# Three of layer 1's four product chunks in float32r passes, and side work moved by one to three pairs

## Chip, cores and metric

One NeuronCore of one Trainium2 chip runs the whole kernel. The metric is the device time of one execution in microseconds (us), lower is better; a comparison of two kernels goes by medians of several executions.

## What is computed

A recommendation model for 1024 samples. For each sample, 32 table rows of 32 floats are gathered (e: 32 fields x 32 features). Two layers of a compressed interaction network follow; each multiplies every field of the input with every row of the previous layer, feature by feature, and applies a filter:

```python
z = jnp.einsum('bhd,bmd->bhmd', x0, prev)   # every pair of fields
cur = relu(jnp.einsum('bpd,pn->bnd', z.reshape(b, h * m, d), W))
# layer 1: prev = x0, 32*32 pairs -> 128 rows; layer 2: 32*128 pairs -> 128 rows
```

The sums over the features of both layers' outputs, with 16 dense features, go through a tower 272 -> 512 -> 256 -> 1 with relu. All is float32; products must be nearly exact, so that a float32r matmul, which is quick but rounds its operands, is done as three passes over high and low parts.

## The kernel before, in words

The work is cut into T = 64 **tiles**: block b of 128 samples (8 blocks) times a group of 4 features (8 per block, TPB). A tile t has 16 **pairs** (`at` = 0 to 15). For each pair TensorE computes two groups of layer 2, an a group into a_bank and a d group into d_bank, three matmuls of 128x128 by 512 each: L827 (high by high), L828 (w1l), L829 (p_lo). There are three banks of either kind in turn, so group n+3 may start when group n has been read. ScalarE scales the a bank into `scaled` (L432, four instructions of 128 columns), VectorE multiplies the d bank and adds `scaled` into `mixed` (L691, four instructions), GpSimd adds up `mixed` (L337: two `pair` adds and one `a_sum` for every four pairs, then two more sums for the tile) and gathers rows for later blocks (L333, through tile 52).

Beside the pairs of tile t, the **side work** prepares layer 1 of tile t+1 and some of t+2. Its places are constants at the top of the file (L45 to L54): a number is the pair behind which an engine does the step in its own queue.

- Layer 1's products are four chunks k = 0 to 3 of 128 rows by 512 columns and a stack of squares. `products` (L590, the operation is L610) multiplies on VectorE. A chunk in PLAIN is one float32 matmul on TensorE (L809, shown as two instructions). A chunk in SPLIT is rounded by ScalarE (`high_part`, L407, L412), the rest is taken by VectorE (`low_product`, L612, L616), and TensorE makes three float32r matmuls (L813, L814, L815).
- `square` (ScalarE, L414) and `stack_low` (VectorE, L619) make the stack, used by L818.
- L1_AT says behind which pair TensorE adds which chunk into l1_bank (L868, `layer1` L801). After the stack, ScalarE writes p_hi (`layer1_out`, P_AT), VectorE p_lo (`low_part`, P_LO_AT) and the sum of layer 1 (`sum_layer1`, SUM1_AT). The next tile's matmuls wait for p_hi and p_lo (L841, L842).
- l1_bank and x_bank are one PSUM bank each. Between layer 1's result and the next layer 1, l1_bank holds the product of chunk 0 until its low part is taken; x_bank holds the base that all products are made from (`base`, BASE_AT) and then, in place, the product of chunk 3.
- VectorE adds the tile before to layer 2's sum behind pair SUM2_AT (`sum_layer2`, L655, operation L663 or L660), from two operands in SBUF, and folds the sums of a block in the tiles with t % 8 = 0 (FOLD2_AT, L670 and L674) and 1 (FOLD1_AT, L647 to L653).
- In the seven tiles with t % 8 = 5 (TURN_TILE) that have a next block, TensorE transposes half of it into l1_bank behind pair TURN_AT[0], after waiting for z_lo_ready (L863), and the other half into x_bank behind TURN_AT[1] (L785). ScalarE copies them out one pair later (`turn_out`, L381), and `layer1` waits for that (L804). SyncE writes them to DRAM and loads the rolled copies of a tile into xb (`load`, L288) when stack_low two tiles before it is done.

Every engine runs its queue in order, and semaphores are the only order between engines. Before tile 0 the same steps are done once for tiles 0 and 1 from PSUM banks that are still free (spread_bank). After tile 63 comes the tower.

Of the kernel before, what the change touches and what calls it, by code (L numbers as in the profile page):

```python
# [22 lines left out]
F32 = mybir.dt.float32  # L23
# [18 lines left out]
FIRST_BANK = 2  # L42
PAIRS = DG * HALF

SPLIT = (0, 3)  # L45
PLAIN = (1, 2)
Z0_AT, HI0_AT, LO0_AT = 13, 15, 15
Z_AT, HI3_AT, LO3_AT, SQUARE_AT, STACK_AT = (0, 2, 3), 5, 5, (7, 8), 8
L1_AT = {6: 0, 7: 1, 8: 2, 9: 3, 10: 4}
P_AT, P_LO_AT, SUM1_AT, BASE_AT, SUM2_AT = 11, 11, 12, 13, 9  # L50
FOLD1_AT, FOLD2_AT = (6, 7), (10, 14)
TURN_TILE, TURN_AT = TPB - 3, (2, 11)
KEEP_AT = (1, 2, 4, 10)
GATHERED_FIRST = 46  # L54
EARLY = 22
# [13 lines left out]
def build_cin_tower(nc, dense_t, ids, tables, w0_pairs, w0_swapped, w0_last, w1, wt1, bt1, wt2, bt2, wt3, out):  # L69
    ctx = ExitStack()  # L70
    with ctx:
# [20 lines left out]
        z = sb("z", [P, len(PLAIN), C])  # L92
        z_hi = sb("z_hi", [P, len(SPLIT), C], F32R)
        z_lo = sb("z_lo", [P, len(SPLIT), C], F32R)
        rolled_base = sb("rolled_base", [P, 2, C])
        z_stack = sb("z_stack", [3 * F, 2, C], F32R)
        p_hi = sb("p_hi", [P, 2, C], F32R)
        p_lo = sb("p_lo", [P, 2, C], F32R)
# [265 lines left out]
        def _(act):  # L364
# [42 lines left out]
            def high_part(t, k):  # L407

                act.wait_ge(z_ready, CHUNKS * t + k + 1)
                wait(act, l1_done, t)  # L410
                place = spread_bank[k] if t == 0 else l1_bank[:, :] if k == 0 else x_bank[:, :]
                nc.scalar.activation(z_hi[:, SPLIT.index(k), :], place, ACT.Copy).then_inc(z_hi_ready, 1)  # L412

            def square(t, step):  # L414

# [8 lines left out]
            def tile(t):  # L424
                act.wait_ge(e_ready, kept(t))
                for at in range(PAIRS):
                    j, g, n = at // HALF, at % HALF, group_no(t, at)
                    act.wait_ge(a_done, n + 1)
                    wait(act, d_added, n + 1 - 2 * HALF)
                    for h in range(HG):  # L430
                        field = j * F + 2 * HG * g + h
                        last = nc.scalar.activation(scaled[:, at % (2 * HALF), h * N:(h + 1) * N],  # L432
                                                    a_bank[bank_no(t, at)][:, h, :], ACT.Copy,
                                                    scale=e_ring[:, t % (2 * TPB), field:field + 1])
                    last.then_inc(a_scaled, 1)
                    if t == 0 and at in KEEP_AT[1:]:
                        keep_scalars(0, KEEP_AT.index(at))
                    if t // TPB + 1 < BT:
                        b = t // TPB + 1
                        if t % TPB == TURN_TILE and at == TURN_AT[0] + 1:  # L440
                            turn_out(b, 0, l1_bank[:, :])
                        if t % TPB == TURN_TILE and at == TURN_AT[1] + 1:
                            turn_out(b, 1, x_bank[:, :])
                        if t % TPB == TURN_TILE + 1 and at in KEEP_AT:
                            keep_scalars(b, KEEP_AT.index(at))
                    if t + 1 < T:
                        if at == HI3_AT:
                            high_part(t + 1, 3)
                        if at in SQUARE_AT:
                            square(t + 1, SQUARE_AT.index(at))  # L450
                        if at == P_AT:
                            layer1_out(t + 1)
                    if t + 2 < T:
                        if at == BASE_AT:
                            base(t + 2)
                        if at == HI0_AT:
                            high_part(t + 2, 0)
                    if t + 2 >= T and at in SPLIT_HIGH_AT[t % 2]:
                        split_high((t % 2) * len(SPLIT_HIGH_AT[0]) + SPLIT_HIGH_AT[t % 2].index(at))
                    if t + 1 == T and at == FEATURES2_AT - 1:  # L460
                        features2_high(0)
# [99 lines left out]
        def _(dve):  # L561
# [28 lines left out]
            def products(t, k):  # L590
# [8 lines left out]
                if k in PLAIN:  # L599
                    wait(dve, l1_done, t)  # L600
                    to = z[:, PLAIN.index(k), :]
                elif t == 0:
                    to = spread_bank[k]
                elif k == 0:
                    dve.wait_ge(sum1_added, t)
                    to = l1_bank[:, :]
                else:
                    dve.wait_ge(z_ready, CHUNKS * t + k)
                    to = x_bank[:, :]
                nc.vector.tensor_tensor(to, one, other, ALU.mult).then_inc(z_ready, 1)  # L610

            def low_product(t, k):  # L612

                dve.wait_ge(z_hi_ready, len(SPLIT) * t + SPLIT.index(k) + 1)
                place = spread_bank[k] if t == 0 else l1_bank[:, :] if k == 0 else x_bank[:, :]
                nc.vector.tensor_tensor(z_lo[:, SPLIT.index(k), :], place, z_hi[:, SPLIT.index(k), :].bitcast(F32),  # L616
                                        ALU.subtract).then_inc(z_lo_ready, 1)

            def stack_low(t):  # L619
# [57 lines left out]
            def tile(t):  # L677
                dve.wait_ge(e_ready, kept(t))
                for at in range(PAIRS):
# [14 lines left out]
                            op0=ALU.mult, op1=ALU.add)  # L694
                    last.then_inc(d_added, 1)

                    if t == 0 and at == 0:
                        low_product(1, 0)
                    if t + 1 < T:
                        if at in Z_AT and t > 0:  # L700
                            products(t + 1, Z_AT.index(at) + 1)
                        if at == LO3_AT:
                            low_product(t + 1, 3)
                        if at == STACK_AT:
                            stack_low(t + 1)
                        if at == P_LO_AT:
# [3 lines left out]
                    if t + 2 < T:  # L710
                        if at == Z0_AT:
                            products(t + 2, 0)
                        if at == LO0_AT:
                            low_product(t + 2, 0)
                    if t + 2 >= T and at in SPLIT_LOW_AT[t % 2]:
                        split_low((t % 2) * len(SPLIT_LOW_AT[0]) + SPLIT_LOW_AT[t % 2].index(at))
                    if t + 1 == T and at == FEATURES2_AT:
# [62 lines left out]
        def _(pe):  # L780
# [59 lines left out]
            def tile(t):  # L840
                pe.wait_ge(p_ready, t + 1)  # L841
                pe.wait_ge(p_lo_ready, t + 1)  # L842
                for at in range(PAIRS):
# [15 lines left out]
                    if t // TPB + 1 < BT and t % TPB == TURN_TILE:  # L859
                        b = t // TPB + 1  # L860
                        if at == TURN_AT[0]:
                            pe.wait_ge(gathered[b % 2], all_gathered(b))
                            pe.wait_ge(z_lo_ready, len(SPLIT) * (t + 1) + 1)  # L863
                            transposes(b, 0, l1_bank[:, :])
                        if at == TURN_AT[1]:
                            pe.wait_ge(stack_ready, t + 2)
# [104 lines left out]
```

## Time and profile before

| | us |
|---|---|
| median of 3 executions | 1720.62 |
| lowest and highest | 1718.74, 1721.94 |
| the profiled execution, its own time | 1721.52 |
| span of the profiled execution | 1719.5 |
| TensorE matmul busy | 1663.9 (97%) |
| VectorE busy | 1546.8 (90%) |
| GpSimd busy | 1496.5 (87%) |
| ScalarE busy | 1407.3 (82%) |

The span is from the first to the last instruction that the profiler recorded; the time of the same execution is 2.0 us more. In the rows PE is TensorE, PEld its weight loads, DVE VectorE, ACT ScalarE, POOL GpSimd. A row of the timeline is: start us, duration us, engine, line, operation, output<-inputs, shapes, how many were merged (x8 of L691 are two pairs), and in brackets the engine's idle time before it with what ended it. A matmul is shown with 0.39 us, but the next one starts 0.227 us after it: matmuls overlap in the array, so starts are compared, not durations.

### The profile page before, as it was taken

What the parts mean: (1) busy time and instruction counts of PE and PEld (TensorE: products, weight loads), DVE (VectorE), ACT (ScalarE), POOL (GpSimd) and SP (SyncE); (2) the same over time, 40 slices, a digit from 0 to 9 for tenths busy, and PEclk for the clock granted to TensorE, in tenths of its full rate; (3) what the DMA queues carried; (4) which work ended last, traced back from release to release, by engine and by line L of the source; (5) the groups of instructions that cost most, each with busy time, mean ns of one, the idle gap of its engine ahead of it and who ended that gap; (6) DMA issues with size and microseconds to landing.
All of it is one profiled execution on the core that took longest, in us unless ns stands there. A gap on an engine that the chain in (4) does not pass through costs nothing.

```text
span 1719.5 us, 28370 instructions
## 1 busy us (share of the span) xinstructions
PE 1663.9 (97%) x7072; PEld 1315.5 (77%) x7072; DVE 1546.8 (90%) x4820; ACT 1407.3 (82%) x4605; POOL 1496.5 (87%) x1158
## 2 busy tenths in 40 slices
PE   0999999999999999999999999999999999999998
PEld 0777877877877877787777787787787778778775
DVE  2799989999999999999999999999999999999894
ACT  4788888888878888888888888888888888888894
POOL 7799998999989989999989999999998997787782
PEclk9999999999999999999999999999999999999999
DMA  3311221212211121111221122121211112111100
GB/s 76 80 48 58 55 74 53 65 49 67 65 51 48 65 74 48 60 62 37 83 65 47 52 61 74 47 64 58 64 60 58 49 55 80 45 49 62 58 1 1
DMA packets 66945, 97.52 MB, mean 57 GB/s; under 512 B 8602, under 2 KB 25530, under 8 KB 66779
## 3 DMA queue, kind: packets, MB, share of 16 engines
q1 hardware_dynamic: 58586, 91.49, 15.3%
q0 software_dynamic: 8192, 4.21, 2.9%
q8 instruction: 56, 0.92, 0.2%
q14 instruction: 111, 0.90, 0.1%
HBM read 89.38 MB, written 6.30 MB: 56 GB/s over the span
## 4 chain that ended last, share of the span: by engine, by line
PE 95%; POOL 2%; ACT 2%; issue 1%; DVE 0%; DMA 0%; DVEq 0%; ACTq 0%
PE d_bank L827 14%; PE a_bank L827 13%; PE a_bank L828 13%; PE a_bank L829 13%; PE d_bank L829 13%; PE d_bank L828 13%; PE l_bank L809 6%; POOL landing L333 2%; PE l_bank L813 2%; PE l_bank L814 2%; PE l_bank L815 2%; PE l_bank L818 1%; ACT scaled L432 1%; PE a_bank L921 1%; PE a_bank L910 0%
## 5 line engine op out<-in xcount | busy, mean ns | idle before, releaser
L432 ACT ACTIVATE scaled<-a_bank,e_ring 128x128 f32<-128x128 f32 x4096 | 1168.5, 380 | 242.2 <-PE a_bank L829 235.2
L691 DVE SCALAR_TENSOR_TENSOR mixed<-d_bank,e_ring,scaled 128x128 f32<-128x128 f32 x4096 | 1128.6, 346 | 108.8 <-ACT scaled L432 106.0
L337 POOL TENSOR_TENSOR pair<-mixed 128x512 f32<-128x512 f32 x512 | 660.3, 1304 | 121.6 <-DVE mixed L691 106.8
L827 PE MATMUL a_bank<-w1h,p_hi 128*128 128x512 f32 x1024 | 452.2, 442 | 0.0
L827 PE MATMUL d_bank<-w1h,p_hi 128*128 128x512 f32 x1024 | 402.3, 393 | 4.2 <-DVE mixed L691 4.2
L828 PE MATMUL a_bank<-w1l,p_hi 128*128 128x512 f32 x1024 | 399.8, 390 | 0.0
L829 PE MATMUL a_bank<-w1h,p_lo 128*128 128x512 f32 x1024 | 399.7, 390 | 0.0
L829 PE MATMUL d_bank<-w1h,p_lo 128*128 128x512 f32 x1024 | 399.2, 390 | 0.0
L828 PE MATMUL d_bank<-w1l,p_hi 128*128 128x512 f32 x1024 | 398.9, 390 | 0.0
L337 POOL TENSOR_TENSOR a_sum<-pair 128x512 f32<-128x512 f32 x256 | 343.3, 1341 | 20.1
L333 POOL DMA_INDIRECT landing<-in_tbl,ids_all x256 | 254.4, 994 | 46.8 <-issue 14.9
L828 PEld LDWEIGHTS a_bank<-w1l,p_hi 128*128 128x128 f32 x1024 | 192.6, 188 | 65.2 <-issue 30.3
L827 PEld LDWEIGHTS a_bank<-w1h,p_hi 128*128 128x128 f32 x1024 | 192.4, 188 | 64.9 <-issue 30.4
L827 PEld LDWEIGHTS d_bank<-w1h,p_hi 128*128 128x128 f32 x1024 | 192.2, 188 | 58.2 <-DVE mixed L691 18.1
L829 PEld LDWEIGHTS a_bank<-w1h,p_lo 128*128 128x128 f32 x1024 | 192.1, 188 | 41.8
L829 PEld LDWEIGHTS d_bank<-w1h,p_lo 128*128 128x128 f32 x1024 | 192.2, 188 | 40.3
L828 PEld LDWEIGHTS d_bank<-w1l,p_hi 128*128 128x128 f32 x1024 | 192.2, 188 | 39.5
L337 POOL TENSOR_TENSOR a_sum<-a_sum 128x1024 f32<-128x1024 f32 x64 | 154.8, 2418 | 1.9
L809 PE MATMUL l_bank<-z,w 128*128 128x512 f32 x256 | 130.7, 592 | 0.7 <-issue 0.7
L337 POOL TENSOR_TENSOR a_part<-a_sum 128x512 f32<-128x512 f32 x64 | 83.1, 1298 | 5.0
L610 DVE TENSOR_TENSOR z<-x_bank,xb 128x512 f32<-128x512 f32 x124 | 85.1, 687 | 0.0
L663 DVE SCALAR_TENSOR_TENSOR sum<-a_part,sum 128x512 f32<-128x512 f32 x56 | 65.9, 1177 | 0.0
(135 smaller groups left out, 1092.7 us busy)
## 6 DMA issues: line engine op xcount, KB each, us to landing
xb<-x_rows SPq DMA_DIRECT2D x310, 256.0 KB
landing<-in_tbl,ids_all POOLq DMA_INDIRECT x256, 3.1
x_rows<-x_t SPq DMA_DIRECT2D x32, 128.0 KB
x_rows<-x_t SPq DMA_DIRECT2D x32, 64.0 KB
landing<-in_wt SPq DMA_DIRECT2D x1, 512.0 KB, 6.4
e_ring<-in_wt SPq DMA_DIRECT2D x1, 512.0 KB, 11.3
mixed<-in_w_pairs SPq DMA_DIRECT2D x1, 256.0 KB, 3.3
mixed<-in_w_swapped SPq DMA_DIRECT2D x1, 256.0 KB, 2.9
```

The lines of the kernel that those rows point to most:

```text
L333: nc.gpsimd.indirect_dma_start(landing[b % 2][:, f, :], None, tables[f], bass.IndirectOffsetOnAxis(ap=ids_all[:, b, f:f + 1], axis=0)).the ...
L337: nc.gpsimd.tensor_tensor(out_, in0, in1, ALU.add).then_inc(pool_summed, 1)
L432: last = nc.scalar.activation(scaled[:, at % (2 * HALF), h * N:(h + 1) * N], a_bank[bank_no(t, at)][:, h, :], ACT.Copy, scale=e_ring[:, t ...
L610: nc.vector.tensor_tensor(to, one, other, ALU.mult).then_inc(z_ready, 1)
L663: nc.vector.scalar_tensor_tensor(out=sum2[:, :], in0=new, scalar=0.0, in1=sum2[:, :], op0=ALU.max, op1=ALU.add).then_inc(combined, 1)
L691: last = nc.vector.scalar_tensor_tensor(out=mixed[:, slot, cols], in0=d_bank[bank_no(t, at)][:, h, :], scalar=e_ring[:, t % (2 * TPB), fie ...
L809: nc.tensor.matmul(l1_bank[:, :], w0[:, i, :], z[:, i, :], start=first, stop=False)
L813: nc.tensor.matmul(l1_bank[:, :], w0h[:, i, :], z_hi[:, i, :], start=first, stop=False)
L814: nc.tensor.matmul(l1_bank[:, :], w0l[:, i, :], z_hi[:, i, :], start=False, stop=False)
L827: nc.tensor.matmul(o, p_hi[:, par, cols], hi, start=True, stop=False)
L828: nc.tensor.matmul(o, p_hi[:, par, cols], lo, start=False, stop=False)
L829: return nc.tensor.matmul(o, p_lo[:, par, cols], hi, start=False, stop=True)
```

## The change

Chunk 1 moves from PLAIN to SPLIT. It gets a high and a low part, and its product goes into l1_bank, where chunk 0's has been, when chunk 0's low part is taken (`product_place`; for tile 1 it stays in xb). Chunk 0's high and low parts move from pair 15 to pair 0 of the next tile; the products from pairs 13, 0, 2, 3 to 14, 1, 2, 4; the parts of chunk 3 from 5 to 6; the squares, the stack, P, SUM1 and SUM2 by one pair each; the folds by one; the first turn from pair 2 to 4. TensorE's first chunk waits for chunk 1's low part, and so does the first turn. rolled_base, used before tile 0 only, becomes a part of `mixed`. The diff is cut; its parts are in order the constants, the buffers, ScalarE's tile, VectorE's `products` and tile, and TensorE's `layer1` and first turn.

```diff
-SPLIT = (0, 3)
-PLAIN = (1, 2)
-Z0_AT, HI0_AT, LO0_AT = 13, 15, 15
-Z_AT, HI3_AT, LO3_AT, SQUARE_AT, STACK_AT = (0, 2, 3), 5, 5, (7, 8), 8
-L1_AT = {6: 0, 7: 1, 8: 2, 9: 3, 10: 4}
-P_AT, P_LO_AT, SUM1_AT, BASE_AT, SUM2_AT = 11, 11, 12, 13, 9
-FOLD1_AT, FOLD2_AT = (6, 7), (10, 14)
-TURN_TILE, TURN_AT = TPB - 3, (2, 11)
+SPLIT = (0, 1, 3)
+PLAIN = (2,)
+Z0_AT, HI0_AT, LO0_AT = 14, 0, 0
+Z_AT, HI_AT, LO_AT, SQUARE_AT, STACK_AT = (1, 2, 4), (3, 6), (3, 6), (8, 9), 9
+L1_AT = {6: 0, 7: 1, 8: 2, 9: 3, 11: 4}
+P_AT, P_LO_AT, SUM1_AT, BASE_AT, SUM2_AT = 12, 12, 13, 13, 10
+FOLD1_AT, FOLD2_AT = (7, 8), (11, 15)
+TURN_TILE, TURN_AT = TPB - 3, (4, 11)
...
-        rolled_base = sb("rolled_base", [P, 2, C])
+        rolled_base = mixed_flat[:, 3 * C:5 * C].rearrange("p (t c) -> p t c", c=C)
...
+        def product_place(t, k):
+
+            if t == 0:
+                return spread_bank[k]
+            if t == 1 and k == 1:
+                return xb[:, 1, k + 1, :]
+            return x_bank[:, :] if k == 3 else l1_bank[:, :]
...
                     if t + 1 < T:
-                        if at == HI3_AT:
-                            high_part(t + 1, 3)
+                        if at == HI0_AT and t > 0:
+                            high_part(t + 1, 0)
+                        if at in HI_AT:
+                            high_part(t + 1, SPLIT[HI_AT.index(at) + 1])
...
                 else:
-                    dve.wait_ge(z_ready, CHUNKS * t + k)
-                    to = x_bank[:, :]
+                    to = product_place(t, k)
+                    if t > 0 and k == 0:
+                        dve.wait_ge(sum1_added, t)
+                    elif t > 1 and k == 1:
+                        dve.wait_ge(z_lo_ready, len(SPLIT) * t + 1)
+                    elif t > 0 and k == 3:
+                        dve.wait_ge(z_ready, CHUNKS * t + k)
...
-                    if t == 0 and at == 0:
-                        low_product(1, 0)
                     if t + 1 < T:
+                        if at == LO0_AT:
+                            low_product(t + 1, 0)
                         if at in Z_AT and t > 0:
                             products(t + 1, Z_AT.index(at) + 1)
-                        if at == LO3_AT:
-                            low_product(t + 1, 3)
+                        if at in LO_AT:
+                            low_product(t + 1, SPLIT[LO_AT.index(at) + 1])
...
                     wait(pe, sum1_added, t)
+                    if t > 0:
+                        pe.wait_ge(z_lo_ready, len(SPLIT) * t + 2)
...
-                            pe.wait_ge(z_lo_ready, len(SPLIT) * (t + 1) + 1)
+                            pe.wait_ge(z_lo_ready, len(SPLIT) * (t + 1) + 2)
                             transposes(b, 0, l1_bank[:, :])
```

In the text, P_LO 11 is `low_part` behind pair 11, LO0 and LO1 are `low_product` of chunks 0 and 1, Z0 is the product of chunk 0, SUM1 and SUM2 are `sum_layer1` and `sum_layer2`.

## Rows read from the trace of the kernel before

**Rows 1.** The page, parts 1 and 2.

```profile
PE 1663.9 (97%) x7072; PEld 1315.5 (77%) x7072; DVE 1546.8 (90%) x4820; ACT 1407.3 (82%) x4605; POOL 1496.5 (87%) x1158
...
PEclk9999999999999999999999999999999999999999
```

**Rows 2.** The page, part 4, the chain that ended last, by engine.

```profile
PE 95%; POOL 2%; ACT 2%; issue 1%; DVE 0%; DMA 0%; DVEq 0%; ACTq 0%
```

**Rows 3.** Windows: busy time of each engine in one ordinary tile.

```profile
738.34:763.49 25.15, 25.15 (x109) 20.10 (x108) 23.78 (x74) 21.07 (x72) 23.52 (x19) 1.00 0.18 55
```

**Rows 4.** Waits: who waited for whom, us in total, times, longest.

```profile
PEld d_bank L827 <- DVE mixed L691: 18.1, 37, 2.2
```

**Rows 5.** Timeline of TensorE, tile 26, last matmul of pairs 6, 7, 8, 11, 12.

```profile
726.77 0.39 PE L829 MATMUL d_bank<-w1h,p_lo 128*128 128x512 f32 x1
...
728.81 0.39 PE L829 MATMUL d_bank<-w1h,p_lo 128*128 128x512 f32 x1
...
731.06 0.40 PE L829 MATMUL d_bank<-w1h,p_lo 128*128 128x512 f32 x1
...
736.96 0.39 PE L829 MATMUL d_bank<-w1h,p_lo 128*128 128x512 f32 x1
...
738.32 0.39 PE L829 MATMUL d_bank<-w1h,p_lo 128*128 128x512 f32 x1
```

**Rows 6.** Timeline, VectorE from pair 11 to the next tile's 3; last, TensorE's pair 3.

```profile
737.96 1.12 DVE L691 SCALAR_TENSOR_TENSOR mixed<-d_bank,e_ring,scaled 128x128 f32<-128x128 f32 x4 [0.48 <-ACT scaled L432]
...
739.60 1.12 DVE L691 SCALAR_TENSOR_TENSOR mixed<-d_bank,e_ring,scaled 128x128 f32<-128x128 f32 x4
...
742.86 2.15 DVE L691 SCALAR_TENSOR_TENSOR mixed<-d_bank,e_ring,scaled 128x128 f32<-128x128 f32 x8
...
745.52 1.12 DVE L691 SCALAR_TENSOR_TENSOR mixed<-d_bank,e_ring,scaled 128x128 f32<-128x128 f32 x4
...
749.81 1.13 DVE L691 SCALAR_TENSOR_TENSOR mixed<-d_bank,e_ring,scaled 128x128 f32<-128x128 f32 x4
...
747.84 0.39 PE L829 MATMUL d_bank<-w1h,p_lo 128*128 128x512 f32 x1
```

**Rows 7.** Groups of instructions by line: the low part.

```profile
L616 DVE TENSOR_TENSOR z_lo<-l_bank,z_hi 128x512 fp32r<-128x512 f32 x63 | 43.1, 683 | 0.0
```

**Rows 8.** Timeline, tiles 24 and 25: VectorE's pairs 15, 0; TensorE's 15, 0, 2, 3.

```profile
693.87 1.11 DVE L691 SCALAR_TENSOR_TENSOR mixed<-d_bank,e_ring,scaled 128x128 f32<-128x128 f32 x4
...
695.50 1.11 DVE L691 SCALAR_TENSOR_TENSOR mixed<-d_bank,e_ring,scaled 128x128 f32<-128x128 f32 x4
...
691.53 0.39 PE L829 MATMUL d_bank<-w1h,p_lo 128*128 128x512 f32 x1
...
692.89 0.39 PE L829 MATMUL d_bank<-w1h,p_lo 128*128 128x512 f32 x1
...
695.63 0.40 PE L829 MATMUL d_bank<-w1h,p_lo 128*128 128x512 f32 x1
...
697.23 0.40 PE L829 MATMUL d_bank<-w1h,p_lo 128*128 128x512 f32 x1
```

**Rows 9.** Timeline, tile 5, the first turn's weight loads behind pair 2.

```profile
186.34 0.59 PEld L785 LDWEIGHTS l_bank<-ident,landing 128*128 128x128 f32 x4
```

**Rows 10.** Timeline: SUM2 in two tiles, GpSimd's a_sum, a fold, a gather.

```profile
735.34 0.68 DVE L663 SCALAR_TENSOR_TENSOR sum<-a_part,sum 128x512 f32<-128x512 f32 x1
...
760.49 1.79 DVE L663 SCALAR_TENSOR_TENSOR sum<-a_part,sum 128x512 f32<-128x512 f32 x1
...
760.44 1.29 POOL L337 TENSOR_TENSOR a_sum<-pair 128x512 f32<-128x512 f32 x1
...
686.51 0.42 DVE L670 TENSOR_TENSOR fold<-sum 128x256 f32<-128x256 f32 x1
...
686.46 0.95 POOL L333 DMA_INDIRECT landing<-in_tbl,ids_all  x1
```

**Rows 11.** Timeline, before tile 0, TensorE.

```profile
53.48 0.50 PE L813 MATMUL l_bank<-z_hi,w0h 128*128 128x512 f32 x1 [0.28 <-DVE z_lo L616]
```

More of the change, by code:

```diff
@@ L410, in high_part @@
                 wait(act, l1_done, t)
-                place = spread_bank[k] if t == 0 else l1_bank[:, :] if k == 0 else x_bank[:, :]
-                nc.scalar.activation(z_hi[:, SPLIT.index(k), :], place, ACT.Copy).then_inc(z_hi_ready, 1)
+                nc.scalar.activation(z_hi[:, SPLIT.index(k), :], product_place(t, k), ACT.Copy).then_inc(z_hi_ready, 1)
             def square(t, step):
@@ L455, in tile @@
                             base(t + 2)
-                        if at == HI0_AT:
-                            high_part(t + 2, 0)
                     if t + 2 >= T and at in SPLIT_HIGH_AT[t % 2]:
@@ L524, in _ @@
                 square(0, step)
+            high_part(0, 1)
             high_part(0, 3)
@@ L601, in products @@
                     to = z[:, PLAIN.index(k), :]
[L602 to L606, printed above, removed]
-                else:
-                    dve.wait_ge(z_ready, CHUNKS * t + k)
-                    to = x_bank[:, :]
+                else:
+                    to = product_place(t, k)
[5 more added lines that the diff above has]
+                        dve.wait_ge(z_ready, CHUNKS * t + k)
                 nc.vector.tensor_tensor(to, one, other, ALU.mult).then_inc(z_ready, 1)
@@ L614, in low_product @@
                 dve.wait_ge(z_hi_ready, len(SPLIT) * t + SPLIT.index(k) + 1)
-                place = spread_bank[k] if t == 0 else l1_bank[:, :] if k == 0 else x_bank[:, :]
-                nc.vector.tensor_tensor(z_lo[:, SPLIT.index(k), :], place, z_hi[:, SPLIT.index(k), :].bitcast(F32),
+                nc.vector.tensor_tensor(z_lo[:, SPLIT.index(k), :], product_place(t, k), z_hi[:, SPLIT.index(k), :].bitcast(F32),
                                         ALU.subtract).then_inc(z_lo_ready, 1)
@@ L712, in tile @@
                             products(t + 2, 0)
-                        if at == LO0_AT:
-                            low_product(t + 2, 0)
                     if t + 2 >= T and at in SPLIT_LOW_AT[t % 2]:
```

## Prediction

> **What bounds the kernel now.** I read the page first: TensorE is busy 97% of the span at an unthrottled clock, VectorE 90%, GpSimd 87%, ScalarE 82% [rows 1]. The chain that ended last is 95% TensorE, so a microsecond taken from TensorE's work shortens the run, and a microsecond in which TensorE waits lengthens it [rows 2]. The windows view of one ordinary tile (25.15 us) says how near the others are: TensorE 25.15, VectorE 23.78, GpSimd 23.52, ScalarE 21.07 [rows 3]. The waits say that TensorE's weight loads already stand behind `mixed` 37 times [rows 4]. So the question is not whether the edit saves TensorE work, but whether VectorE and the new waits give it back.
>
> Throughout, **lag** of a pair is the start of its `mixed` on VectorE less the start of the last matmul (L829) of its d group. Group n+3 may start only when `mixed` n is done, so the lag is what TensorE feels.
>
> **The tile in numbers.** In the TensorE rows a pair with nothing behind it takes 1.36 us (736.96 to 738.32), one with a float32r chunk behind it 2.04 (726.77 to 728.81), one with a plain float32 chunk 2.25 (728.81 to 731.06); 731.06 to 736.96 is 5.90 = 2.25 + 2.04 + 1.61, so the stack chunk adds 0.25 [rows 5]. On VectorE a pair with a side operation takes 1.63 (737.96 to 739.60), one without 1.03 (742.86 to 745.52 is two pairs, one of either kind: 2.66) [rows 6]. So over a plain pair of TensorE the lag grows by 0.27 where there is side work and falls by 0.33 where there is none. It can't fall below 1.00, where `mixed` waits for ScalarE's `scaled` (737.96 less 736.96) [rows 5, 6].
>
> **Chunk 1 in float32r: gain.** Plain costs 2.25 - 1.36 = 0.89, three passes 2.04 - 1.36 = 0.68: 0.21 a tile, in the 63 tiles that compute a next layer 1: **-13.2 us**, all on the path. The Trainium skill, FP8 and Floating Point Precision, section TensorE Precision Notes, has true FP32 as four passes through the array. By it the plain chunk would be 4 x 0.227 = 0.91 and the gain 14.3; the row has 0.89, and the row decides.
>
> **The added work.** VectorE gets one more low part per tile, 0.68 [rows 7], ScalarE one more high part, of the same 128x512. ScalarE has 25.15 - 21.07 = 4.1 us of room in a tile [rows 3]: nothing, covered by its waits for TensorE; were that cover gone, up to 0.7 a tile. VectorE has 1.4 us in the tile as a whole, but the room lies at pairs 7 to 11, where layer 1's chunks stretch TensorE's pairs, and the side work doesn't.
>
> **Where VectorE's side work lands.** Between the floor (lag 1.00) and pair 3, today: P_LO 11, SUM1 12, Z0 13, LO0 15, products 0 and 2. Today's lag at pair 3 is 749.81 - 747.84 = 1.97 [rows 6]. After the edit: P_LO 12, SUM1 13, Z0 14, LO0 0, products 1 and 2, then LO1 3, product 4. Starting from 1.00 at pair 12: 1.27 at 13, 1.54 at 14, 1.82 at 15, 1.49 at 0 (nothing at 15), 1.76 at 1, 2.03 at 2, **2.30 at 3**, 2.57 at 4. From what lag does TensorE lose? A `mixed` with lag 693.87 - 691.53 = 2.34 in pair 15 left pairs 1 and 2 at 1.37 each (692.89 to 695.63); the next, with 695.50 - 692.89 = 2.61, made pair 3 take 1.60, a loss of 0.24 [rows 8]. So the edge is 2.34 to 2.37, and beyond it every hundredth is lost. Pair 3 passes by 0.04. Pair 4 may have 0.68 more, since chunk 0 stands ahead of group 7. I cost it at **0**, the nearest row saying 0.01; the bounds are 0 and a miss by 0.1, about 0.07 in each of some 56 ordinary tiles, 4 us.
>
> **The new wait ahead of layer 1** (L808, LO1 done). LO1 starts 1.03 after `mixed` 3 and takes 0.69: with 0.06 for the semaphore it is done 2.30 + 1.72 + 0.06 = 4.08 after pair 3's last matmul starts; chunk 0's weight load is due three pairs after that start, at 4.08, and 0.1 late costs nothing. **0**, bounds 0 and 0.1 x 63 = 6.
>
> **The turn: loss.** In seven tiles (t = 5, 13 ... 53) TensorE transposes the next block into l1_bank. Today it does so behind pair 2 and its weight load goes out with the pair's last matmul, at 186.34: no wait [rows 9]. After the edit l1_bank holds product 1 until LO1, which VectorE does behind `mixed` **3**, while TensorE stands behind pair **4**, and everything else of TensorE is queued behind that wait. LO1 is done 4.08 after pair 3's last matmul start; the first transpose would start at 1.36 + 0.23 = 1.59. TensorE waits 2.49 us, seven times: **+17.4 us**. Nothing covers it: its matmuls are in order, ScalarE and VectorE merely catch up. Bounds: 1.2 each (LO1 with the lag at its floor of 1.00) and 3.0 (lag 2.8), so 8 to 21 us. ScalarE's turn_out at pair 5 then ends about 3.0 us after the transposes start, chunk 0's load is due at 2.97: 0 to 0.1.
>
> **SUM2 from pair 9 to 10.** It reads two SBUF operands. At 735.34 it took 0.68, at 760.49 it took 1.79, GpSimd's a_sum having started at 760.44 [rows 10]: who comes first decides. The same rule is in the Trainium skill, SBUF — State Buffer, section SBUF: two separate sides: the pair of ports that the two engines share is locked for a whole instruction; the trace agrees. After the edit SUM2 comes 1.83 later in the tile (2.04 for a pair and its chunk, less the 0.21 saved), GpSimd 0.33 later, since its last `pair` waits for `mixed` 15, whose lag goes from 1.49 to 1.82. So a_sum ends at 1.29 + 0.33 = 1.62 and SUM2 comes at 1.83, in the gather; a gather from 686.46 did not hold the fold at 686.51, which took 0.42 [rows 10]. I take 0.68 in every tile. In ordinary tiles that is worth nothing to TensorE, but it keeps the floor at pair 12.
>
> **Folds.** Most of today's 37 waits lie in the tiles t % 8 = 0 and 1; at 0.24 each they cost about 8.9 us. Afterwards the fold behind pair 11 (blocked in part, 0.83) lifts pair 12 by 0.2, the one behind pair 15 (0.28) by 0.4 more: lag about 2.95 at pair 3, 0.6 lost, seven times, 4.2. **-4.7 us**, bounds -8 and +2; I take -4.
>
> **Start.** The low chain there sets when layer 1 of tile 0 can run: L813 waited for z_lo [rows 11]. One more low part ahead of it: **+0.7**. The rest costs nothing: rolled_base moves into `mixed`, which is not written before it is read; the stack chunk at pair 11 leaves P_LO done 1.5 us before the next tile; the load of xb is set off one pair later, but still a tile and four pairs ahead of its use, and no other DMA, and nothing on SP's or GpSimd's queue, moves.
>
> **Sum:** -13.2 + 17.4 - 4 + 0.7 = +0.9 on the profiled execution (span 1719.5, time 1721.5): 1722.4. That execution is 0.9 above the median of 1720.6, so **1721.5** as a median. No change: a measurement of this kernel can tell 0.2%, 3.4 us, from none.
>
> **Rivals.** (A) *Slower: VectorE too late at pair 3 in every tile.* The margin is 0.04 us. It decides if SUM2 takes more than about 1.03: then the lag doesn't come back to 1.00 by pair 12. For it: 1.79 or nearly that was seen in about half the tiles [rows 10]. Against: the margin of 0.21 worked out above, renewed each tile. Blocked in the 52 tiles with gathers, all later lags rise by 0.80, pair 3 reaches 3.10, 0.76 each, 40 us: 1761; in half of them 1741; a bare miss by 0.1 to 0.2 with a quick SUM2, 4 to 10 us: 1726 to 1732. (B) *Faster: the wait at the turn is half what I say,* because VectorE stands nearer to TensorE in these tiles. For it: their lags fall when the transposes give it time. Against: that is after the turn, and pairs 0 to 3 are as elsewhere. Half the loss: 1712.8; none: 1704.1. (C) *The folds gain nothing,* as VectorE is at the edge there anyway: 1725.5, or 1728 where they get worse.
>
> **Chances.** The forecast's case (1716 to 1726) 0.60, A in any form 0.22, C 0.08, B 0.10. The forecast lies 1 us above now, so most of its own case is within 3.4 us of now: 0.45 of 0.60, with 0.10 slower and 0.05 faster. With A and C nearly all slower and B faster: faster 0.15, same 0.47, slower 0.38. The range goes to 1713 (B, half) and 1732 (A, bare): left out are A with a blocked SUM2 and B whole.
>
> **What would show it.** Pairs with chunk 1 behind them 2.04 apart; ordinary tiles 24.94 long; in seven tiles a wait of 2.5 us of l_bank's transposes for VectorE's z_lo (L616's line); lag 2.30 at pair 3; SUM2 at 0.68. It is wrong if ordinary tiles are longer than 25.0, if SUM2 has a mean over 1, or if the waits at the turn sum to less than 12 or more than 21 us.

## The result

Over 4 executions the changed kernel has a median of 1757.46 us (1757.31 to 1758.01), the kernel before 1719.68 beside it: **2.2% slower**, ratio 1.022 (95% interval 1.020 to 1.024). The forecast was 1721.5, its range ended at 1732. The profiled execution took 1758.01.

The page after, parts 1, 2 and 4 (line numbers of the changed kernel: `mixed` is L698, the layer-2 matmuls are L834 to L836, the turn L790, the low parts L623):

```profile
span 1756.0 us, 28753 instructions
...
PE 1678.7 (96%) x7136; PEld 1321.5 (75%) x7136; DVE 1570.6 (89%) x4884; ACT 1435.1 (82%) x4670; POOL 1477.7 (84%) x1158
...
PE 79%; DVE 14%; issue 3%; ACT 2%; POOL 2%; DMA 0%; DVEq 0%; ACTq 0%
```

In the chain that ended last, TensorE has 79% where it had 95, and VectorE 14 where it had 0 [rows 2]. The waits say where TensorE stands:

```profile
PEld d_bank L834 <- DVE mixed L698: 33.5, 83, 2.1
...
PE l_bank L790 <- DVE z_lo L623: 17.1, 7, 2.4
...
PEld l_bank L820 <- issue: 12.7, 55, 0.3
...
PEld l_bank L825 <- DVE z_stack L630: 8.1, 7, 1.5
```

`mixed` holds weight loads 83 times where it was 37 [rows 4]; the turn waits exist, and are the forecast 17; two kinds of wait are new, for the first chunk (L820) and for the stack chunk (L825). The periods of the tiles place all of it. A period is the start of one tile's first a-group matmul to the next tile's; the table has medians over the seven blocks that have folds or turns, in us.

| tile t % 8 = | 0 | 1 | 2 | 3, 4, 7 | 5 | 6 | sum of 63 |
|---|---|---|---|---|---|---|---|
| before | 25.61 | 26.37 | 25.15 | 25.15 | 26.11 | 25.15 | 1599.2 |
| after | 25.34 | 27.53 | 25.53 | 25.06 | 29.94 | 25.45 | 1635.2 |

The sums of all 63 periods differ by 36.0. The start before tile 0 grew from 56.64 to 58.17 and the tail from tile 63 on shrank from 63.74 to 62.63, together 0.4. So nearly all of the 36.5 lies in tiles: 23.1 in those with the turn, 10.5 in those with or after folds, 2.2 in the tile after the turn and 0.3 in the other 28, of which the ordinary ones, which were to be 0.21 shorter, are 0.09 shorter.

**The first chunk.** Timeline of TensorE and its weight loads, pairs 6 and 7 of tile 27, and VectorE's low part of chunk 1:

```profile
772.27 0.40 PE L836 MATMUL d_bank<-w1h,p_lo 128*128 128x512 f32 x1
...
774.40 0.39 PE L836 MATMUL d_bank<-w1h,p_lo 128*128 128x512 f32 x1
...
772.45 0.19 PEld L820 LDWEIGHTS l_bank<-z_hi,w0h 128*128 128x128 f32 x1 [0.22 <-issue]
...
771.54 0.68 DVE L623 TENSOR_TENSOR z_lo<-l_bank,z_hi 128x512 fp32r<-128x512 f32 x1
```

The low part ends at 772.22, 4.04 after the last matmul of pair 3 began (768.18); I had 4.02 and then 0.06 for the semaphore. The weight load was due at 772.27, and it went at 772.45, 0.23 after the low part's end. The pair takes 2.13 where one with a chunk in float32r takes 2.04 (774.40 to 776.44 in the same tile). It is a tenth in each ordinary tile.

**The turn.** Timeline of TensorE, tile 13:

```profile
399.22 0.39 PE L836 MATMUL d_bank<-w1h,p_lo 128*128 128x512 f32 x1
402.05 0.85 PE L790 MATMUL l_bank<-ident,landing 128*128 128x128 f32 x4 [2.44 <-DVE z_lo L623]
402.55 0.78 PE L834 MATMUL a_bank<-w1h,p_hi 128*128 128x512 f32 x1
...
403.98 0.63 PE L834 MATMUL d_bank<-w1h,p_hi 128*128 128x512 f32 x1
404.40 0.63 PE L835 MATMUL d_bank<-w1l,p_hi 128*128 128x512 f32 x1
404.83 0.63 PE L836 MATMUL d_bank<-w1h,p_lo 128*128 128x512 f32 x1
```

The wait is 2.44, where 2.49 was forecast. But after it the matmuls start 0.42 to 0.43 apart instead of 0.227, and the granted clock is 0.50 from 402.40 to 405.60 where it was 1.00 from 391 to 399: TensorE has fallen to the lower of its two clock levels, 1.2 GHz. Before that it had done nothing for the 2.44 of the wait. The Trainium skill (TensorE: Matmul & The Clock Gate, Part 1: The HAM clock gate) has 426.7 ns from start to start for 512 columns at that level; the rows agree. The four turn tiles in which this happens take 29.94 to 30.13, the three others 28.53 to 28.57: 1.5 us each, 6.0 in all, beside the wait.

**The folds.** Timeline of VectorE and GpSimd, tile 8 behind pair 11, then tile 9 behind pair 8:

```profile
285.59 1.99 DVE L677 TENSOR_TENSOR fold<-sum 128x256 f32<-128x256 f32 x1
...
283.77 0.96 POOL L341 DMA_INDIRECT landing<-in_tbl,ids_all  x1
284.75 2.54 POOL L345 TENSOR_TENSOR pair<-mixed 128x512 f32<-128x512 f32 x2
287.37 1.37 POOL L345 TENSOR_TENSOR a_sum<-pair 128x512 f32<-128x512 f32 x1
...
306.87 2.18 DVE L658 TENSOR_TENSOR feat<-fold 128x128 f32<-128x128 f32 x1
...
306.33 2.55 POOL L345 TENSOR_TENSOR pair<-mixed 128x512 f32<-128x512 f32 x2
```

The fold came 0.84 after GpSimd had begun the first of two adds that stood in its queue one behind the other (284.75 to 287.29), and it ended 0.29 after the *second*. A third add stood right behind (`a_sum`, 287.37), and that one did not hold it. I had let it wait for the first only and given it 0.83. In the last block, where GpSimd gathers no more, the same two lines take 0.42 and 0.35. The lateness goes on: the stack's low part is late in tile 9, and TensorE's stack chunk waits (L825, seven times: once in each of the six tiles t % 8 = 1 from 9 to 49, and in tile 62).

What did hold: in tile 27 the lags of pairs 3 and 5 are 2.33 (770.51 less 768.18) and 2.87; the forecast for pair 3 was 2.30. SUM2 took 0.68 in 55 of its 56 instructions (L670), so rival A's blocked SUM2 did not come.

### The profile page after: what moved, and what is told of

Its sections match the earlier page's. It is cut to its first block, busy times and chain, and to the rows that moved or that the text cites. A ratio compares the mean times of both kernels' runs of the same rounds, so it can differ in the third digit from the quotient of the medians.

```text
span 1756.0 us, 28753 instructions
## 1 busy us (share of the span) xinstructions
PE 1678.7 (96%) x7136; PEld 1321.5 (75%) x7136; DVE 1570.6 (89%) x4884; ACT 1435.1 (82%) x4670; POOL 1477.7 (84%) x1158
## 4 chain that ended last, share of the span: by engine, by line
PE 79%; DVE 14%; issue 3%; ACT 2%; POOL 2%; DMA 0%; DVEq 0%; ACTq 0%
PE d_bank L834 11%; PE a_bank L834 11%; PE a_bank L835 11%; PE a_bank L836 11%; PE d_bank L835 11%; PE d_bank L836 11%; DVE mixed L698 9%; PE l_bank L816 3%; PE l_bank L820 2%; PE l_bank L821 2%; PE l_bank L822 2%; ACT scaled L439 2%; POOL landing L341 2%; DVE z_lo L623 1%; PE l_bank L825 1%
## 5 line engine op out<-in xcount | busy, mean ns | idle before, releaser
L698 DVE SCALAR_TENSOR_TENSOR mixed<-d_bank,e_ring,scaled 128x128 f32<-128x128 f32 x4096 | 1129.5, 339 | 120.6 <-ACT scaled L439 113.6
L834 PE MATMUL a_bank<-w1h,p_hi 128*128 128x512 f32 x1024 | 427.7, 418 | 0.0
L834 PE MATMUL d_bank<-w1h,p_hi 128*128 128x512 f32 x1024 | 408.8, 399 | 3.0 <-DVE mixed L698 3.0
L836 PE MATMUL a_bank<-w1h,p_lo 128*128 128x512 f32 x1024 | 400.7, 391 | 0.0
L836 PE MATMUL d_bank<-w1h,p_lo 128*128 128x512 f32 x1024 | 400.4, 391 | 0.0
L345 POOL TENSOR_TENSOR a_sum<-pair 128x512 f32<-128x512 f32 x256 | 335.3, 1310 | 20.1
L341 POOL DMA_INDIRECT landing<-in_tbl,ids_all x256 | 246.9, 965 | 46.9 <-issue 15.1
L834 PEld LDWEIGHTS d_bank<-w1h,p_hi 128*128 128x128 f32 x1024 | 192.7, 188 | 75.5 <-DVE mixed L698 33.5
L834 PEld LDWEIGHTS a_bank<-w1h,p_hi 128*128 128x128 f32 x1024 | 193.1, 189 | 53.7 <-issue 15.2
L836 PEld LDWEIGHTS a_bank<-w1h,p_lo 128*128 128x128 f32 x1024 | 192.9, 188 | 42.0
L836 PEld LDWEIGHTS d_bank<-w1h,p_lo 128*128 128x128 f32 x1024 | 193.0, 188 | 41.1
L419 ACT ACTIVATE z_hi<-l_bank 128x512 fp32r<-128x512 f32 x125 | 77.5, 620 | 16.0 <-DVE l_bank L618 15.7
L618 DVE TENSOR_TENSOR l_bank<-x_bank,xb 128x512 f32<-128x512 f32 x124 | 84.9, 685 | 0.0
L623 DVE TENSOR_TENSOR z_lo<-l_bank,z_hi 128x512 fp32r<-128x512 f32 x125 | 84.4, 676 | 0.0
```

Of the source, the lines that this page charges most:

```text
L341: nc.gpsimd.indirect_dma_start(landing[b % 2][:, f, :], None, tables[f], bass.IndirectOffsetOnAxis(ap=ids_all[:, b, f:f + 1], axis=0)).the ...
L345: nc.gpsimd.tensor_tensor(out_, in0, in1, ALU.add).then_inc(pool_summed, 1)
L419: nc.scalar.activation(z_hi[:, SPLIT.index(k), :], product_place(t, k), ACT.Copy).then_inc(z_hi_ready, 1)
L623: nc.vector.tensor_tensor(z_lo[:, SPLIT.index(k), :], product_place(t, k), z_hi[:, SPLIT.index(k), :].bitcast(F32), ALU.subtract).then_inc ...
L698: last = nc.vector.scalar_tensor_tensor(out=mixed[:, slot, cols], in0=d_bank[bank_no(t, at)][:, h, :], scalar=e_ring[:, t % (2 * TPB), fie ...
L834: nc.tensor.matmul(o, p_hi[:, par, cols], hi, start=True, stop=False)
```

## The experiments

Each was timed against the kernel before on the same chip. `after` is the changed kernel. The periods at the end are in the table's terms.

**e1: the folds where they were.**

```diff
-FOLD1_AT, FOLD2_AT = (7, 8), (11, 15)
+FOLD1_AT, FOLD2_AT = (6, 7), (10, 14)
```

> The changed kernel with the folds where they were (FOLD1_AT 6, 7, FOLD2_AT 10, 14). In the changed kernel the tiles t % 8 = 0, 1, 2 are 25.33, 27.52 and 25.53 us against 25.06 for an ordinary one, 3.2 a block, and the fold behind pair 11 takes 1.99, the one behind pair 8 2.18, each behind two GpSimd adds. Theory (separate costs that add up): behind pair 10 the fold follows SUM2 in the gather and takes about 0.42; 1.5 to 2.5 a block come back, so 8 to 14 us less, about 1746. Rival (VectorE is the bound whatever the place, its added 0.68 a tile shows everywhere): within 3 us of the changed kernel, 1755 or more.

Measured 1768.17 (1768.0 to 1774.04), ratio 1.028: *slower* than after by 11. The expectation fell. Fold2, now behind SUM2, started in the hundredth in which GpSimd's add began (284.27) and took 1.6, and feat1 behind pair 7 took up to 2.61; the median of tiles t % 8 = 1 is 30.23. So an old place isn't a good one; GpSimd's timetable has shifted too.

The profiled execution is the slowest of the four, 1774.04, and its trace shows why. Five of the tiles t % 8 = 1 have 30.22 to 30.28 and a sixth 28.77: in the five the clock falls as it does at a turn. TensorE, tile 9:

```profile
310.26 0.50 PE L834 MATMUL d_bank<-w1h,p_hi 128*128 128x512 f32 x1 [0.88 <-DVE mixed L698]
...
312.01 0.53 PE L825 MATMUL l_bank<-z_stack,w_stack 96*128 96x512 f32 x1 [0.79 <-DVE z_stack L630]
...
312.76 0.63 PE L835 MATMUL a_bank<-w1l,p_hi 128*128 128x512 f32 x1
313.19 0.63 PE L836 MATMUL a_bank<-w1h,p_lo 128*128 128x512 f32 x1
```

The granted clock is 0.50 from 312.40 to 315.60. So no wait of 2.4 is needed for it: two of 0.88 and 0.79 stood before this fall, 1.75 apart. A late fold costs the clock too.

**e2: the turn through x_bank**, behind pairs 11 and 13, the next base behind 14; nothing waits for chunk 1's low part any more.

```diff
-TURN_TILE, TURN_AT = TPB - 3, (4, 11)
+TURN_TILE, TURN_AT = TPB - 3, (11, 13)
...
-                            turn_out(b, 0, l1_bank[:, :])
+                            turn_out(b, 0, x_bank[:, :])
...
-                            pe.wait_ge(z_lo_ready, len(SPLIT) * (t + 1) + 2)
-                            transposes(b, 0, l1_bank[:, :])
+                            pe.wait_ge(stack_ready, t + 2)
+                            transposes(b, 0, x_bank[:, :])
```

> The changed kernel with both halves of the turn through x_bank, behind pairs 11 and 13, the base behind pair 14: no transpose waits for chunk 1's low part. Theory: the seven waits (2.44 each) go, and so does the lower clock behind four of them (about 1.5 us each): 17 + 6 = 23 less, about 1734. Rival (VectorE is the bound, the waits only show its lateness): less than 10 us less, 1747 or more. If the lower clock is not tied to the wait, 17 less, 1740.

Measured 1731.48 (1731.04 to 1732.68), ratio 1.007: 26.0 less than after. Turn tiles 25.99 instead of 28.5 or 30.1, the tile after them 25.15 instead of 25.45. It is the largest part of the loss, and it hangs on where the transposes stand: 24.0 less in the seven turn tiles and 1.6 in the seven after them (one of which has 25.79).

**e3: the kernel before, with the wait alone.** The first turn, still behind pair 2, also waits for the `mixed` of that pair.

```diff
                             pe.wait_ge(z_lo_ready, len(SPLIT) * (t + 1) + 1)
+                            pe.wait_ge(d_added, group_no(t, at) + 1)
```

> The kernel before, with nothing changed but that the first turn (behind pair 2 in seven tiles) also waits until VectorE has done mixed of pair 2: a wait of about 2.65 us in each. Theory: 7 x 2.65 = 18.5 more for the wait, and in some of the seven tiles matmuls 0.427 apart instead of 0.227 for some microseconds, up to 1.5 each: 1738 to 1749. Rival (the wait is given back, since VectorE catches up in it): 10 us or less more, below 1730, no lower clock.

Measured 1744.75 (1742.38 to 1745.53), ratio 1.014: +24.8. Its waits:

```profile
PE l_bank L785 <- DVE mixed L691: 18.4, 7, 2.7
```

18.4 are the waits; turn tiles are 28.85 to 29.01 in three blocks and 30.37 to 30.65 in four, 26.1 more in sum than before's, of which 3.4 come back in the fold tiles. A wait of this length for TensorE alone reproduces both parts. The tile after the turn stays at 25.15 here.

**e4: one side operation less ahead of chunk 1's low part.** Chunk 2's product moves from behind pair 2 to behind pair 4, chunk 3's product and parts one pair later. Chunk 1's parts stay behind pair 3, and its low part comes earlier because VectorE is less late there.

```diff
-Z_AT, HI_AT, LO_AT, SQUARE_AT, STACK_AT = (1, 2, 4), (3, 6), (3, 6), (8, 9), 9
+Z_AT, HI_AT, LO_AT, SQUARE_AT, STACK_AT = (1, 4, 5), (3, 7), (3, 7), (8, 9), 9
```

> The changed kernel with product 2 moved from behind pair 2 to behind pair 4, product 3 from 4 to 5, chunk 3's parts from 6 to 7. So one side operation less stands ahead of chunk 1's low part. Theory: lag at pair 3 falls from 2.34 to 2.07, layer 1's first chunk no longer stands 0.1 late, ordinary tiles go from 25.06 to 24.95; the waits at the turn are 0.27 shorter, block-end tiles lose less: 6 + 2 + 2 = 10 less, about 1747. Rival (the 0.1 is a price of the float32r chunk following the pair, not of its wait): ordinary tiles stay at 25.06, 1753 or more.

Measured 1738.63 (1738.52 to 1738.92), ratio 1.011: 18.8 less than after, more than expected, since I had not counted the clock. Ordinary tiles 24.96, so the missing tenth is the wait at the first chunk. The turn waits shrank:

```profile
PE l_bank L790 <- DVE z_lo L623: 12.9, 7, 1.8
```

All seven turn tiles are 27.92 to 27.96, against 28.5 or 30.1: after a wait of 1.84 no matmul ran at the lower clock. The fold tiles stay at 27.52, so they are a cause of their own.

**e6: the folds alone, moved.** Fold1 and fold2 together behind pair 7 of tile t % 8 = 1, feat1 and feat2 behind pair 7 of the next, the zeros of the one after that.

```diff
-FOLD1_AT, FOLD2_AT = (7, 8), (11, 15)
+FOLD_AT = 7
...
+                    if t > TPB and t % TPB in (1, 2, 3) and at == FOLD_AT:
+                        fold_layer1(t // TPB - 1, t % TPB - 1)
+                        if t % TPB < 3:
+                            fold_layer2(t // TPB - 1, t % TPB - 1)
...
                 if t % TPB == 0:
+                    wait(dve, rows_folded, 2 * (t // TPB) - 1)
                     nc.vector.tensor_scalar(sum2[:, :], new, 0.0, None, ALU.max).then_inc(combined, 1)
```

> The kernel after with the folds alone moved: fold1 and fold2 behind pair 7 of tile t%8 = 1, feat1 and feat2 behind pair 7 of t%8 = 2, the copy of zeros behind pair 7 of t%8 = 3. Theory (folds cost 3.2 us per block because two of them are held for 1.6 to 1.9 us by two queued GpSimd adds, and the stack chunk is late after it): the folds take 0.4 each, tiles t%8 = 0 to 2 fall to 25.1 to 25.4, 7 blocks x 2.5 = -17: 1740 (1737 to 1745). Rival (the place of a fold does not matter, any two adds of VectorE between GpSimd's meet them): tile t%8 = 1 at 27.5 again, 1755 to 1760.

Measured 1733.03 (1732.03 to 1735.43), ratio 1.009: 24.4 less than after. Tiles t % 8 = 0, 1 and 2 all at 25.07. Timeline of tile 9, VectorE and GpSimd:

```profile
302.26 0.42 DVE L654 TENSOR_TENSOR fold<-sum 128x256 f32<-128x256 f32 x1
302.59 0.42 DVE L679 TENSOR_TENSOR fold<-sum 128x256 f32<-128x256 f32 x1
302.93 1.13 DVE L700 SCALAR_TENSOR_TENSOR mixed<-d_bank,e_ring,scaled 128x128 f32<-128x128 f32 x4
...
302.35 1.49 POOL L341 DMA_INDIRECT landing<-in_tbl,ids_all  x1
303.86 2.54 POOL L345 TENSOR_TENSOR pair<-mixed 128x512 f32<-128x512 f32 x2
```

Both folds are over 0.85 before the two adds begin, and the gather beside them takes 1.49 where it otherwise takes 0.96. The gain is above the 17 expected, in part for a reason that the turn tiles show: only one of seven is at 30.03, the others 28.53 to 28.59. The profiled executions of after and e6 are 26.0 apart. Three fewer falls of the clock are 4.6 of it, the fold tiles 20.3.

**e10, e11: each layer's fold moved alone.** e10, then e11:

```diff
+                    if t > TPB and t % TPB in (1, 2, 3) and at == FOLD1_AT:
+                        fold_layer1(t // TPB - 1, t % TPB - 1)
...
+                    if t > TPB and t % TPB in (1, 2) and at == FOLD2_AT:
+                        fold_layer2(t // TPB - 1, t % TPB - 1)
```

> The kernel after with layer 1's fold alone moved (fold1, feat1, zeros behind pair 7 of tiles t%8 = 1, 2, 3); layer 2's folds stay behind pairs 11 and 15 of t%8 = 0. Theory (feat1, held for 1.9 us behind pair 8, makes the stack's low part and the stack chunk late and costs most of t%8 = 1; fold2, held for 1.6 us behind pair 11, costs 0.27 in t%8 = 0 and carries its lateness into the head of t%8 = 1): t%8 = 1 falls from 27.5 to 25.4, 7 x 2.1 to 2.5: 1741 (1737 to 1745), nearly all of e6's gain. Rival (the two add up only together, each alone costs half): about 1746 to 1750.

> The kernel after with layer 2's fold alone moved (fold2 and feat2 behind pair 7 of tiles t%8 = 1 and 2); layer 1's folds stay behind pairs 7 and 8 of t%8 = 1, so fold1, feat1, zeros and fold2 stand in a row there. Theory (feat1 is held as before, with fold2's 0.42 ahead of it): t%8 = 0 falls to 25.06 (7 x 0.27 = -2) and t%8 = 1 stays at 27.5 or gains 0.4: 1756 (1753 to 1760). Rival (the lateness that fold2 carries into t%8 = 1 is what makes feat1 meet the two adds): t%8 = 1 at 25.5, 1741 to 1745.

Measured 1753.98 and 1754.29, ratios 1.020 and 1.020: 3.5 and 3.2 less than after. The theory of e10 fell, and so did its rival. In e11 the range held and t % 8 = 0 fell to 25.06 as expected, but t % 8 = 1 gained 0.8 instead of 0.4 at most, and falls of the clock hid most of it. In e10 the held operation is another one (VectorE, then GpSimd, tile 9):

```profile
310.48 2.16 DVE L668 TENSOR_SCALAR sum<-a_part 128x512 f32<-128x512 f32 x1
...
310.06 0.96 POOL L341 DMA_INDIRECT landing<-in_tbl,ids_all  x1
311.04 1.30 POOL L345 TENSOR_TENSOR pair<-mixed 128x512 f32<-128x512 f32 x1
```

SUM2 came 0.42 into the gather and ended after the add behind it; t % 8 = 1 is 26.74 and the next 26.01. In e11 feat1 takes 2.60 instead of 2.19, with t % 8 = 1 at 26.76. By the medians of the periods the fold tiles gain 7 x 0.3 = 2 in e10 and 7 x 1.05 = 7 in e11, and the turn tiles give back 3.3 and 4.8, with 30.1 in six and in all seven of them. (e10's profiled execution took 1757.4, the slowest of its four.) A hold removed in one place comes up in the next operation; only e6, with all folds clear of the adds, is rid of them.

**e7: SUM2 back behind pair 9.**

```diff
-P_AT, P_LO_AT, SUM1_AT, BASE_AT, SUM2_AT = 12, 12, 13, 13, 10
+P_AT, P_LO_AT, SUM1_AT, BASE_AT, SUM2_AT = 12, 12, 13, 13, 9
```

> The kernel after with SUM2 back behind pair 9 (it stands behind pair 10 in after). This undoes one of the moves. Theory: behind pair 9 it meets GpSimd's adds that run there and takes 1.5 to 2.3 in place of 0.68 in most tiles; VectorE's slack at pair 9 is about 1, so the product of chunk 3 and the layer 1 chunks are pushed by 0.5 in part: +5 to +30, 1762 to 1787. Rival (the place is as good as the one behind pair 10, as in the kernel before, where it took 0.68): 1755 to 1760.

Measured 1774.49 (1772.45 to 1774.95), ratio 1.032: +17. Groups by line, e7, then after:

```profile
L670 DVE SCALAR_TENSOR_TENSOR sum<-a_part,sum 128x512 f32<-128x512 f32 x56 | 77.0, 1375 | 1.7
```

```profile
L670 DVE SCALAR_TENSOR_TENSOR sum<-a_part,sum 128x512 f32<-128x512 f32 x56 | 39.8, 710 | 0.0
```

Ordinary tiles are 25.4 instead of 25.06. This is rival A's mechanism made to happen: it costs about 0.35 a tile for 0.67 of blocking, where A was priced at 0.76 for 0.80, and the move of SUM2 is what kept it away. Six turn tiles have a fall of the clock where after has four, 3 of the 17. One row of e7 also shows a way between two adds. Its fold2, VectorE then GpSimd:

```profile
287.76 0.41 DVE L677 TENSOR_TENSOR fold<-sum 128x256 f32<-128x256 f32 x1
...
286.50 2.83 POOL L345 TENSOR_TENSOR pair<-mixed 128x512 f32<-128x512 f32 x2
```

Here the fold came 1.26 into the first of the two adds, near its end, and took 0.41; the pair of adds took 2.83 instead of 2.54.

**e5: all three moved**, the turn as in e2, the low parts as in e4, the folds as in e6.

> The kernel after with three things altered: both turn halves go through x_bank behind pairs 11 and 13 (as in e2), chunks 1 and 2's high and low parts sit behind pairs 4/5 and 3/7 (as in e4), and the folds are spread over pair 7 of tiles t%8 = 1, 2 and 3 (fold1 and fold2; feat1 and feat2; the copy of zeros), a place where VectorE is late anyway and GpSimd's queue was seen without two adds back to back. Theory (the loss is three separate things: the turn waits with their slower clock -26, the 0.1 wait of chunk 0 and its kin -6, folds blocked behind two queued GpSimd adds about -18): ordinary tiles 24.96, turn tiles 26.0, tiles t%8 = 1 to 3 within 0.4 of ordinary, the folds at 0.4 each; 1708 (1704 to 1714), which is 10 under the kernel before. Rival (the parts share a cause, or the folds are blocked wherever they stand): t%8 = 1 stays at 27.5, 1725 to 1731.

Measured **1703.13 us** (1702.21 to 1703.21), ratio **0.991** (0.989 to 0.992): 54 less than after and 0.9% less than the kernel before. The page of e5, parts 1 and 4:

```profile
PE 1646.3 (97%) x7136; PEld 1330.0 (78%) x7136; DVE 1547.5 (91%) x4884; ACT 1438.6 (85%) x4670; POOL 1484.8 (87%) x1158
...
PE 94%; DVE 2%; POOL 2%; ACT 1%; issue 1%; DMA 0%; DVEq 0%; ACTq 0%
```

The weight loads that wait for `mixed` are down from 83 to six:

```profile
PEld d_bank L837 <- DVE mixed L700: 4.8, 6, 2.2
```

Tiles are 24.96, turn tiles 25.9. I had 1708: the fold tiles came to 24.96 flat rather than within 0.4 of it.

**e8: e5 with chunk 1 as one plain matmul**, for the price of the form alone. It reads the weights of chunk 2, the only plain ones that the kernel holds (the expectation below says chunk 0's), and only the high part of chunk 1. The exact product of chunk 1 is left out.

```diff
+                elif k == 1 and t > 0:
+                    pe.wait_ge(z_lo_ready, len(SPLIT) * t + 2)
+                    nc.tensor.matmul(l1_bank[:, :], w0[:, 0, :], z_hi[:, 1, :].bitcast(F32), start=first, stop=False)
```

> e5 with chunk 1 of layer 1 as one plain float32 matmul for tiles 1 to 63 (reads the high parts and chunk 0's plain weights of another column; everything that VectorE and ScalarE do for chunk 1 stays). It leaves the meaning of chunk 1 out; only its form is measured. Theory (the only saving of the change is TensorE's: one float32 pass group at 0.89 against three float32r at 0.68, 0.21 a tile): 63 x 0.21 = +13 over e5: 1721 (1717 to 1725). Rival (VectorE bounds the stretch of layer 1's chunks, so PE's time there is hidden): within 3 of e5.

Measured 1714.10 (1713.49 to 1714.49), ratio 0.997: 11.0 more than e5, tiles 25.15 against 24.96. The saving is 0.19 a tile.

**e9: the kernel before with its folds moved as in e6**, the fair partner of e5.

> The kernel before with the folds alone moved, as in e6: fold1 and fold2 behind pair 7 of tile t%8 = 1, feat1 and feat2 behind pair 7 of t%8 = 2, the zeros behind pair 7 of t%8 = 3. It is the fair partner of e5: what is left between the two is the layer-1 form, with the moves that it needs. Theory (folds at pair 7 are not held by GpSimd's adds and fall into VectorE's slack in before too): before's tiles t%8 = 0 and 1 fall from 25.4 and 26.1 to 25.15, 7.8 us in all over the seven blocks: 1712 (1709 to 1715), and e5 is 8 to 9 under it, close to e8 less e5 (11). Rival (pair 7 is followed by before's squares and the stack's low part at once, so the 0.8 us of folds makes the stack late): 1717 to 1724.

Measured 1713.58 (1713.22 to 1714.65), ratio 0.9965 (0.995 to 0.998): 6.3 under before. All tiles but the turn's are 25.15. Against e5's 0.9906 it leaves 0.59%, 10 us, for the float32r form.

| periods, us | us | t % 8 = 0 | 1 | 2 | ordinary | 5 | 6 |
|---|---|---|---|---|---|---|---|
| e2 | 1731.5 | 25.34 | 27.54 | 25.55 | 25.07 | 25.99 | 25.15 |
| e4 | 1738.6 | 25.34 | 27.52 | 25.19 | 24.96 | 27.95 | 25.11 |
| e6 | 1733.0 | 25.07 | 25.07 | 25.07 | 25.07 | 28.55 | 25.45 |
| e5 | 1703.1 | 24.96 | 24.96 | 24.96 | 24.96 | 25.92 | 24.98 |

## Why the prediction was wrong

The forecast was +0.9 and the profiled executions differ by 36.5. By its own steps:

- **Chunk 1 in float32r, -13.2.** Right in kind; it measured 0.19 a tile, 12.0, and 11.0 us in e8 less e5.
- **The new wait ahead of layer 1, 0. Failed, +6.** The low part ended when I said. The time from its end to the weight load is 0.23, and I had taken 0.06; I had also called 0.1 late free. My upper bound, 6, was the value. e4 shows it: ordinary tiles 24.96 once the part comes earlier.
- **The turn, +17.4.** The waits are 17.1, seven times 2.44, and the turn tiles without a fall of the clock cost 17.6 ((28.54 - 25.06 - 0.96) x 7, 0.96 being their excess before). **What was missing is a term for the clock after them, +6.0**: four falls of 1.5. I had priced the wait as idle time only. e3 shows both parts in the kernel before.
- **Folds, -4. This step failed most: +12.5.** Over an ordinary tile of the same kernel, before's tiles t % 8 = 0 to 2 of the seven blocks cost 7.9 in sum (6.3 us in e9), after's 20.4 (20 in e6). The premise that failed is that a held operation waits for one add of GpSimd. With two in a row it waited for both, 1.99 to 2.60 for work of 0.42 or less; I had 0.83 and 0.28, and my bounds of -8 and +2 had no such case. Layer 1's folds, behind pairs 7 and 8 of t % 8 = 1, had no term at all, and 15.5 of the 20.4 stand in those tiles.
- **The tile after the turn, not in the sum, +2.8.** Seven tiles at 25.45 instead of 25.06. e2 brings it down to 25.15 in most blocks, so it belongs to the turn as the changed kernel has it; the wait alone doesn't make it, as e3's stays at 25.15, an ordinary tile there. I read it as ScalarE having the turn's copy and p_hi behind the same pair 12, but that was not tried alone.
- **Start, +0.7.** It measured +1.5, but e3 and e9, whose start is before's, have 58.01 and 57.71 where the profiled execution of before has 56.64, so the term can't be told from the difference between executions. The tail gave 1.1 back, which the forecast did not have: it is 62.6 wherever SUM2 stands behind pair 10, and 63.7 in before, e3 and e9 and in e7, where it stands behind pair 9.
- **VectorE's side work, 0; SUM2 at 0.68.** Right: lag 2.33 for 2.30 at pair 3, and no ordinary tile lost anything there. Rival A stayed away for the reason given; e7 puts 17 us on it, less than half of the 40 that A had for nearly as many blocked SUM2.

Sum: -12.0 + 6.3 (63 x 0.1) + 17.6 + 6.0 + 12.5 + 2.8 + 0.4 = 33.6 of 36.5. Tiles 19, 20 and 62 have 2.5 of the rest: 0.7 and 1.0 where one SUM2 took 2.31, and 0.8.

Of the rivals, C names the folds as what fails, but at 1728 at the worst it was priced from the same single add.

Left open: why some waits are followed by the lower clock and others aren't. Of 49 turn waits between 2.4 and 2.8 (after, e1, e3, e6, e7, e10, e11), 32 were, from one in seven in e6 to seven in seven in e11 with the same 2.44; of the seven of 1.84, none; of e1's six pairs of 0.9 and 0.8, five. The number differs between executions of one kernel too. The mean granted clock of an execution tells it: 0.999 with one fall (e6, profiled), 0.996 with four (after), 0.993 with seven (e11), 0.991 with nine (e1). After has 0.996 in all its four executions; e6's others have 0.998, 0.996 and 0.998, and the one with 0.996 is its slowest, 1735.43. So a few us between two of these kernels are this.

## What to carry to other kernels

When an operation moves by a pair, lay the other engine's timetable beside it, not just its own: what it costs is decided by what stands in GpSimd's queue when it arrives. A wait of TensorE has two prices, its length and what the clock does after it, and two short waits close together can have the second price too (e1); look first for another bank that lets the wait go, as e2 did. A saving of a few tenths per tile on the bounding engine is real (e5) but is smaller than one misplaced operation per block, so a change of form should be judged with its neighbours placed anew, and against a kernel before that got the same care (e9).

## What the runs showed of the hardware

- A VectorE operation on SBUF that begins early in the first of two `pair` adds of GpSimd waits for both: 1.99 us for a fold of 0.42 behind pair 11, behind two adds that take 2.54 together (287.29 is the end of the second, 287.58 of the fold). The Trainium skill (SBUF — State Buffer, section SBUF: two separate sides) has the shared pair held for a whole instruction, the other fully blocked. One held instruction of 1.3 would have given 0.9; the rows have two, and the rows decide. Over the thirteen traces, up to tile 55, all 60 operations that began at most 0.87 into the first of two such adds waited for both, and the six that began 1.25 or more into it, all folds of e7, took 0.42. Between a `pair` add and the `a_sum` behind it, which starts 0.08 after its end, all 38 got in.
- Beside a gather with an add right behind it, it depends on when: 382 operations that began up to 0.33 after the gather's start took their usual time, and all 24 that began 0.34 or more after it lasted until after the end of the add. Folds 0.09 before and 0.24 after the start took 0.42, and the gather 1.49 instead of 0.96 (e6); SUM2, 0.42 into a gather, took 2.16 for work of 0.42 (e10), and 0.53 into one, in tile 19 of after, 2.31 for work of 0.68. Why the limit lies there was not found.
- After 32 of 49 waits of 2.4 to 2.8 us TensorE's matmuls were 0.42 to 0.43 us apart instead of 0.227 for a while, at a granted clock of 0.50, which cost 1.5 us each; after waits of 1.84 never, but after two of 0.88 and 0.79 close together in five of six tiles of e1.
- From the end of VectorE's low part to the weight load that waited for it: 0.23 us (772.22 to 772.45), in 48 of after's 55.
